# Who builds the diagonal sets of a selective scan, where dt's bias is added, and in which order the scan's inputs are kept

## The chip, the cores and the metric

The kernel runs on one core of a Trainium2 chip. The metric is the device time of one execution in microseconds. The kernel before takes 18330.21 us (median of 3 runs, 18327.27 to 18349.21). One core has five engines with a queue each: PE (TensorE, matmuls into PSUM), DVE (VectorE), ACT (ScalarE), POOL (GpSimd) and SP (SyncE, which only issues transfers here). They work in parallel and wait for each other on semaphores.

## The reference

Four images of 64 x 64 pixels with 128 channels go through four layers. Layers 0 and 1 are the ones that the change touches. Each projects to 256 channels, convolves, and then runs four selective scans over the 4096 pixels in four directions (by rows, by columns, and both backwards):

```
delta = softplus(dt_raw + dt_bias)                 # 256 channels x 4096 pixels
def step(h, inp):                                  # h: 256 channels x 16 states
    u_i, d_i, b_i, c_i = inp
    dA = exp(d_i[..., None] * A)
    h = h * dA + (d_i * u_i)[..., None] * b_i[:, None, :]
    y = einsum('gdn,gn->gd', h, c_i)
    return h, y
```

In layer 0 the four directions share delta, B and C; in layer 1 each direction has its own weights, so its own delta, B and C. Layer 2 is an additive attention, and the ends of layers 2 and 3 are routed experts; none of that changes.

## The kernel before, in words

For each image the program does: front of layer 0 (norm, projection, convolution), its scans, its back; the same for layer 1; then the attention. A tail over all images follows. Barriers stand between these stages, so each scan stage begins and ends on its own. There are 8 scan stages, 4 of layer 0 and 4 of layer 1.

**One iteration.** A scan stage has 32 iterations: 4 directions (k = 0 to 3) times 8 chunks of 512 pixels. In layer 0 the direction changes fastest, and a new delta, B and C come every fourth iteration. In layer 1 one direction is done for its 8 chunks, then the next, and a new delta, B and C come in every iteration. An iteration has 16 steps n = 0 to 15. A step covers 2 tiles of 128 x 512, which the code calls a pair: 16 steps x 2 tiles x 128 rows are the 256 channels x 16 states.

**One step** passes through four engines:

- ACT (`decays`, L529) makes two tiles exp(A delta), two steps ahead; 6 such tiles are kept (NA).
- PE (`Pe.inputs`, L383) multiplies du (turned, pixels on partitions) by diagonal matrices that hold B, and so gets (delta u) B in PSUM, one step ahead; two PSUM areas alternate (`b_pair`). It waits until the scans of two steps earlier are done.
- DVE (`scan`, L609) runs the recurrence on both tiles into H, of which 4 steps' worth are kept (NHS).
- POOL (`weigh`, L711) multiplies both tiles by C into G (6 steps' worth), and PE (`ysum`, L405) sums over the states, one or two steps later (the table LAG says which).

**Once in a while** other work stands between the steps. The *diagonal set* of one state n is four 128 x 64 blocks, each a mask (`pair`, or `anti` for backward directions of layer 1) times a column of B. `built` says at which step a set is made: set n - 2 at step n, and sets 14 and 15 at steps 0 and 1. `by_pool` says who makes it: ACT with four small instructions (L468), or POOL with one (L699). In layer 1 POOL makes 6 of 16 sets (0, 1, 9, 13, 14, 15), in layer 0 none but in the first iteration of a stage.

For the next delta: at step 12 PE multiplies the pixels by `wx` (`xproj`, L333), at 13 ACT copies the rows to SBUF (`copy_rows`, L455), at 14 PE multiplies the dt rows by `wdt` (`dt`, L350), at 15 and 0 ACT takes |x| and relu(x) of dt plus its bias (`abs_relu`, L481 and L482, one half of the channels each), at 1 to 3 come exp, log and square, on POOL `small` (L668, after step 3), on DVE a max and an add (L589 after step 6, L594 after step 7). At step 1 PE turns B (`turn_b`, L341), which waits for `abs_relu`.

For the next iteration POOL multiplies delta by u after step 6 (`Pool.inputs`: L689 as two instructions, L681 as four for the column directions of layer 1). It writes du in blocks of 64 pixels in which the two halves of the chunk alternate, so that one 128-column transpose on PE brings pixel block j of both halves onto partitions 0 to 63 and 64 to 127. PE does 8 such transposes at step 10 (`turn_du`, L360), ACT copies them at step 11 (L506).

On DVE, layer 1 saves each pair's last column as the next chunk's start (`keep_state`, L623), one reduction a step after the first scan of the next step; `keep_y` (L638, L634) adds an iteration's sums to the image at step 3.

All engines issue in the order that their `run` method writes; nothing is scheduled by a planner.

## Time and profile before

| | us |
|---|---|
| median of 3 runs | 18330.21 |
| profiled execution | 18316.22 |
| its span | 18314.5 |
| PE busy | 14934.4 (82%) |
| ACT busy | 13849.4 (76%) |
| DVE busy | 12320.7 (67%) |
| POOL busy | 11188.3 (61%) |

The shares are means over very different stages: in a scan stage all four engines work nearly all the time, while in the attention POOL does almost nothing and ACT is the busiest. So the shares of the whole span say little about the scans, and windows within a scan stage are read instead. In the first image the scans of layer 0 run from about 140 to 1440 us, those of layer 1 from about 1640 to 3115 us. In lists of groups "busy" of neighbouring instructions overlaps a little: an instruction's printed duration includes its start-up, which lies under the end of the one before. What an instruction costs its engine is the distance between two starts. Matmuls in fp32 show as two records each; transposes as one.

### The profile page before, as it was taken

To read this page: it belongs to the slowest core of one execution; us is meant where nothing else is said; L and a number is where in the kernel's file an instruction comes from. 1 tells how busy PE (TensorE), PEld (TensorE's weight loads), DVE (VectorE), ACT (ScalarE), POOL (GpSimd) and SP (SyncE) were. 2 spreads that over 40 slices of the span, in tenths; PEclk is the share of its full clock that TensorE was granted. 3 is DMA by queue.
4 is the path that set the end of the run, shared out by engine and by line. 5 is a ranking of instruction groups with operands and counts; after the bars stand their busy time and mean duration, and the time that the engine had idled before them with its cause. 6 is when DMAs were issued, how large, how long until landed. Compare 5 with 4: busy or idle time off the path is not lost. (4 is left out here: it accounts for less than half of the span.)

```text
span 18314.5 us, 706197 instructions
## 1 busy us (share of the span) xinstructions
PE 14934.4 (82%) x316868; PEld 8018.6 (44%) x316868; DVE 12320.7 (67%) x13376; ACT 13849.4 (76%) x23399; POOL 11188.3 (61%) x5861
## 2 busy tenths in 40 slices
PE   8888988777888898777888898877788888877777
PEld 4554554223554455323455455422355445532333
DVE  8997998103998899411899799810399889941133
ACT  5775887996775788799577688799677578879933
POOL 7995998001996999300699599800299699930000
PEclk9999999888999999988999999988899999998877
DMA  1121222000221222000112122200022122200033
GB/s 54 61 63 50 72 73 59 1 1 24 62 62 47 70 73 73 23 1 1 56 61 62 50 73 73 59 1 1 25 62 62 47 70 73 73 23 1 1 120 125
DMA packets 490166, 908.52 MB, mean 50 GB/s; under 512 B 87345, under 2 KB 94145, under 8 KB 483537
## 3 DMA queue, kind: packets, MB, share of 16 engines
q1 hardware_dynamic: 487120, 863.20, 15.7%
q8 instruction: 2487, 40.75, 0.9%
q14 instruction: 559, 4.57, 0.1%
HBM read 656.29 MB, written 38.80 MB: 38 GB/s over the span
## 5 line engine op out<-in xcount | busy, mean ns | idle before, releaser
L711 POOL TENSOR_TENSOR arena<-xT,arena 128x1024 f32<-128x1024 f32 x4096 | 9804.8, 2534 | 95.6 <-DVE xT L609 88.7
L609 DVE TENSOR_TENSOR_SCAN xT<-arena,ps 128x512 f32<-128x512 f32 x7168 | 8615.7, 1264 | 262.2 <-ACT arena L529 76.8
L529 ACT ACTIVATE arena<-arena,na 128x512 f32<-128x512 f32 x8192 | 5780.3, 718 | 2405.1 <-DVE xT L609 2308.3
L383 PEld LDWEIGHTS ps<-arena 64*64 64x64 f32 x262144 | 4372.7, 138 | 3962.0 <-DVE xT L609 2423.3
L383 PE MATMUL ps<-arena 64*64 64x64 f32 x262144 | 4944.7, 225 | 1074.0 <-DVE xT L609 992.3
L405 PE MATMUL ps<-arena,pair 128*64 128x512 f32 x16384 | 4339.0, 627 | 237.3 <-POOL arena L711 232.3
L1209 ACT ACTIVATE arena<-V,arena 128x1536 f32<-128x1536 f32 (+42 forms) x3072 | 4099.9, 1428 | 82.2 <-PE ps L1171 81.4
L1171 PE MATMUL ps<-arena,w2pick 128*32 128x512 f32 (+3 forms) x18432 | 2362.7, 655 | 1216.6 <-ACT arena L1199 746.3
L1234 DVE COPY arena<-ps 128x512 f32<-128x512 f32 (+2 forms) x576 | 356.6, 644 | 3603.8 <-PE ps L1147 3603.8
L1259 POOL TENSOR_SCALAR_AFFINE_SELECT arena<-arena 128x128 f32<-128x128 f32 x128 | 37.4, 292 | 4479.6 <-ACT arena L1199 4479.6
L1171 PEld LDWEIGHTS ps<-arena,w2pick 128*32 128x32 f32 x18432 | 585.4, 123 | 2797.1 <-issue 1213.5
L405 PEld LDWEIGHTS ps<-arena,pair 128*64 128x64 f32 x16384 | 908.5, 137 | 1168.2 <-POOL arena L711 489.6
L609 DVE TENSOR_TENSOR_SCAN xT<-arena,zero,ps 128x512 f32<-128x512 f32 x1024 | 1232.7, 1263 | 148.1 <-ACT arena L529 80.7
L668 POOL TENSOR_TENSOR arena<-arena 128x1024 f32<-128x1024 f32 x160 | 410.6, 2566 | 1246.6 <-ACT arena L499 1246.6
L468 ACT ACTIVATE arena<-pair,arena 128x64 f32<-128x64 f32 x4448 | 1163.0, 334 | 0.0
L468 ACT ACTIVATE arena<-anti,arena 128x64 f32<-128x64 f32 x2560 | 671.6, 333 | 0.0
L1155 PE MATMUL ps<-ypad,arena 128*128 128x129 f32 x4224 | 579.3, 284 | 74.2 <-DVE arena L1234 74.2
L1155 PEld LDWEIGHTS ps<-ypad,arena 128*128 128x128 f32 x4224 | 517.5, 193 | 128.5 <-DVE arena L1234 121.6
L689 POOL TENSOR_TENSOR arena<-arena,V 128x512 f32<-128x512 f32 x384 | 535.6, 1469 | 11.6 <-DVE arena L594 11.6
L878 PE MATMUL ps<-ypad,arena 128*128 128x512 f32 x1152 | 495.8, 592 | 0.0
L638 DVE TENSOR_TENSOR ypad<-ypad,ps 128x1024 f32<-128x1024 f32 x224 | 423.3, 1890 | 42.0 <-PE ps L405 42.0
L699 POOL TENSOR_TENSOR arena<-anti,arena 128x256 f32<-128x256 f32 x384 | 373.9, 974 | 0.0
(220 smaller groups left out, 10065.6 us busy)
## 6 DMA issues: line engine op xcount, KB each, us to landing
arena<-c_rows_dram SPq DMA_DIRECT2D x4096, 128.0 KB, 2.9
arena<-arena SPq DMA_DIRECT2D x640, 256.0 KB
arena<-in_u_dram SPq DMA_DIRECT2D x64, 1024.0 KB, 7.4
residual_dram<-xT SPq DMA_DIRECT2D x10, 2048.0 KB, 6.3
xT<-residual_dram SPq DMA_DIRECT2D x48, 256.0 KB, 5.0
xT<-in_xT_dram SPq DMA_DIRECT2D x4, 2048.0 KB, 8.4
xT<-in_xT_dram SPq DMA_DIRECT2D x32, 256.0 KB, 4.8
xT<-residual_dram SPq DMA_DIRECT2D x4, 2048.0 KB, 7.7
```

Of the source, the lines that this page charges most:

```text
L383: m = e.matmul(b[HP * x:HP * x + HP, u, at:at + HP], duT[HP * r:HP * r + HP, it % 2, j, g * HP:g * HP + HP], D[HP * r:HP * r + HP, 2 * q + ...
L405: m = e.matmul(ps[HP * u:HP * u + HP, Y0 + h, :], pair[:, :], G[:, 2 * (i % NGS) + u, :], start=(q == 0), stop=(q == NQ - 1))
L468: i = e.activation(D[:, n, x, :], anti[:, :] if st.turn_b else pair[:, :], ACT.Copy, scale=BTs[:, p % 2, NS * x + n:NS * x + n + 1])
L529: e.activation(decay[:, j % NA, :], turned(d) if st.turn_b else d, ACT.Exp, scale=w["na"][:, st.kw, g, q:q + 1]).then_inc(a_ready, 1)
L609: e.tensor_tensor_scan(H[:, 2 * (i % NHS) + h, :], decay[:, j % NA, :], b_pair(i)[:, h, :], first, ALU.mult, ALU.add).then_inc(scan_done, 1)
L638: e.tensor_tensor(m, m, y, ALU.add).then_inc(evac, 1)
L689: i = e.tensor_tensor(o, d, u, ALU.mult)
L711: e.tensor_tensor(G[:, 2 * (i % NGS):2 * (i % NGS) + 2, :], H[:, 2 * (i % NHS):2 * (i % NHS) + 2, :], c.to_broadcast([P, 2, T]), ALU.mult) ...
L878: m = e.matmul(ps[:, 6 + c % 2, :], diag[:, tap, :], padv[:, 0, a:a + ROWS, tap % 3:tap % 3 + W], start=(tap == 0), stop=(tap == 8))
L1155: o = e.matmul(ps[:, 6, 0:P + 1], scoresT[:, (z % 4) * T + y * P:(z % 4) * T + y * P + P], tok[:, 4 * z + y, :], start=(z == 0 and y == 0) ...
L1171: m = e.matmul(ps[32 * c:32 * c + 32, x, 0:n], w2pick[:, u, :], tanh[(4 * u + c) % NT][:, x * T:x * T + n], start=(u == 0), stop=(u == 3))
L1209: e.activation(tanh[(4 * u + c) % NT][:, 0:n], a_g[:, a.off:a.off + n], ACT.Tanh, bias=f_bias[:, f:f + 1]).then_inc(th_done, 1)
```

## The change

Five edits, told as what the code now does:

1. `by_pool`: in layer 1 POOL makes only sets 0 and 15; ACT makes the other 14 (before 10).
2. dt's bias is one more row of `wdt`, multiplied by a row of ones: XR grows from 40 to 41, `wx` gets a column of zeros, and `copy_rows` adds 1.0 to that row by a bias operand (`one_row`). `abs_relu` therefore needs no bias per half, and takes both halves with one Abs and one Relu of 128 x 1024, at step 0.
3. `keep_state` of layer 1 saves two pairs with one reduction of 128 x 4, at every second step.
4. `Pool.inputs` writes du in the order of time. It takes both channel halves in one instruction of 128 x 1024; only the column directions of layer 1 need two (128 x 512 each).
5. `turn_du` no longer transposes 128 x 128: it makes 16 plain matmuls of a 128 x 64 piece of du as weights with the identity, two of them (r = 0, 1) into the two halves of the partitions.

```
-            return n % 2 == 1 if p == 0 else ly == 1 and n in (0, 1, 9, 13, 14, 15)
+            return n % 2 == 1 if p == 0 else ly == 1 and n in (0, 15)
...
                 for j in range(4):
                     for h in range(2):
-                        m = e.transpose(ps[:, M0 + j // 2, (j % 2) * 2 * P + h * P:(j % 2) * 2 * P + h * P + P],
-                                        du[:, h, j * P:j * P + P], ident[:, :])
+                        for r in range(2):
+                            at = 2 * P * r + HP * j
+                            m = e.matmul(ps[HP * r:HP * r + HP, M0 + j // 2, (j % 2) * 2 * P + h * P:(j % 2) * 2 * P + h * P + P],
+                                         du[:, h, at:at + HP], ident[:, :], start=True, stop=True)
...
-                e.activation(cr[0:CR + XR, :], ps[0:CR + XR, M0, 0:T // 2], ACT.Copy).then_inc(cr_done, 1)
+                e.activation(cr[0:CR + XR, :], ps[0:CR + XR, M0, 0:T // 2], ACT.Identity, bias=one_row[0:CR + XR, :]).then_inc(cr_done, 1)
...
-                if h == 0 and p >= 2:
+                if p >= 2:
                     e.wait_ge(rep_done, 64 * (p - 1))
-                raw = ps[:, M0:M0 + 2, T // 2 * h:T // 2 * h + T // 2]
-                e.activation(tmp[:, h, :].rearrange("p (r t) -> p r t", r=2), raw, ACT.Abs, bias=bias)
-                e.activation(delta[:, p % 2, h, :].rearrange("p (r t) -> p r t", r=2), raw, ACT.Relu, bias=bias).then_inc(ar_done, 1)
+                raw = ps[:, M0:M0 + 2, :].rearrange("p r (h t) -> p h r t", h=2)
+                e.activation(tmp[:, :, :].rearrange("p h (r t) -> p h r t", r=2), raw, ACT.Abs)
+                e.activation(delta[:, p % 2].rearrange("p h (r t) -> p h r t", r=2), raw, ACT.Relu).then_inc(ar_done, 1)
...
                         if late and n == 0:
-                            s.abs_relu(ly, late, 1)
+                            s.abs_relu(late)
...
-                        if prep and n == 15:
-                            s.abs_relu(ly, prep, 0)
...
-                if st.last or ly == 0:
+                if st.last or ly == 0 or n % 2 == 0:
                     return
                 e.wait_ge(scan_done, 2 * i + 2)
-                x = 2 * (i % NHS)
-                e.tensor_reduce(carry[:, 0, 2 * n:2 * n + 2], H[:, x:x + 2, T - 1:T],
+                x = 2 * (i % NHS) - 2
+                e.tensor_reduce(carry[:, 0, 2 * n - 2:2 * n + 2], H[:, x:x + 4, T - 1:T],
...
-                for h in range(2):
-                    u = order(ly, st.k % 2, st.nat, h)
-                    d = delta[:, st.p % 2, h, :]
-                    o = blocks(du[:, h, :])
...
+                d, o = delta[:, st.p % 2], du[:, :, :]
+                if ly == 1 and st.k % 2:
+                    for h in range(2):
+                        i = e.tensor_tensor(o[:, h, :].rearrange("p (g w h) -> p g w h", g=2, w=16),
+                                            d[:, h, :].rearrange("p (g w h) -> p g w h", g=2, w=16), order(1, 1, st.nat, h), ALU.mult)
+                else:
+                    u = V[:, :, st.nat * T:st.nat * T + T]
...
+                    i = e.tensor_tensor(o, d, u, ALU.mult)
+                i.then_inc(du_done, 1)
```

How this moves the order on three engines. POOL, one iteration of layer 1, direction 0, before (L711 `weigh`, L699 a diagonal set, L668 `small`, L689 du):

```order
L668 TENSOR_TENSOR arena<-arena 128x1024
L699 TENSOR_TENSOR arena<-pair,arena 128x256
L711 TENSOR_TENSOR arena<-xT,arena 128x1024 x3
L689 TENSOR_TENSOR arena<-arena,V 128x2x4x64 x2
L711 TENSOR_TENSOR arena<-xT,arena 128x1024 x5
L699 TENSOR_TENSOR arena<-pair,arena 128x256
L711 TENSOR_TENSOR arena<-xT,arena 128x1024 x4
L699 TENSOR_TENSOR arena<-pair,arena 128x256
L711 TENSOR_TENSOR arena<-xT,arena 128x1024
L699 TENSOR_TENSOR arena<-pair,arena 128x256
L711 TENSOR_TENSOR arena<-xT,arena 128x1024
L699 TENSOR_TENSOR arena<-pair,arena 128x256
```

The same after the change (L706 `weigh`, L694 a set, L663 `small`, L684 du):

```order
L663 TENSOR_TENSOR arena<-arena 128x1024
L706 TENSOR_TENSOR arena<-xT,arena 128x1024 x3
L684 TENSOR_TENSOR arena<-arena,V 128x1024
L706 TENSOR_TENSOR arena<-xT,arena 128x1024 x11
L694 TENSOR_TENSOR arena<-pair,arena 128x256
L706 TENSOR_TENSOR arena<-xT,arena 128x1024
L694 TENSOR_TENSOR arena<-pair,arena 128x256
```

Four of six sets are gone from POOL, and du is one instruction.

ACT around the turn of an iteration in layer 1, before, from step 13 to step 1 (L529 decays, L468 a set, L455 `copy_rows`, L481 and L482 `abs_relu`, L487 exp):

```order
L529 ACTIVATE arena<-arena,na 128x512 x2
L455 ACTIVATE arena<-ps 104x256
L468 ACTIVATE arena<-pair,arena 128x64 x4
L529 ACTIVATE arena<-arena,na 128x512 x2
L468 ACTIVATE arena<-pair,arena 128x64 x4
L529 ACTIVATE arena<-arena,na 128x512 x2
L481 ACTIVATE arena<-ps,dtb 128x512
L482 ACTIVATE arena<-ps,dtb 128x512
L529 ACTIVATE arena<-arena,na 128x512 x2
L481 ACTIVATE arena<-ps,dtb 128x512
L482 ACTIVATE arena<-ps,dtb 128x512
```

After (L527 decays, L467 a set, L454 `copy_rows`, L479 and L480 `abs_relu`):

```order
L527 ACTIVATE arena<-arena,na 128x512 x2
L454 ACTIVATE arena<-ps,one_row 105x256
L467 ACTIVATE arena<-pair,arena 128x64 x4
L527 ACTIVATE arena<-arena,na 128x512 x2
L467 ACTIVATE arena<-pair,arena 128x64 x4
L527 ACTIVATE arena<-arena,na 128x512 x2
L467 ACTIVATE arena<-pair,arena 128x64 x4
L527 ACTIVATE arena<-arena,na 128x512 x2
L479 ACTIVATE arena<-ps 128x1024
L480 ACTIVATE arena<-ps 128x1024
L467 ACTIVATE arena<-pair,arena 128x64 x4
```

A set now stands at steps 15 and 0 too, and all of `abs_relu` at step 0, in two longer instructions.

PE at steps 9 to 12 of layer 1, before (L383 inputs, L405 `ysum`, L360 `turn_du`, L333 `xproj`; here a matmul is counted once):

```order
L405 MATMUL ps<-arena,pair 64x512 x2
L383 MATMUL ps<-arena 64x64 x32
L360 MATMUL ps<-ident,arena 128x128 x8
L383 MATMUL ps<-arena 64x64 x32
L405 MATMUL ps<-arena,pair 64x512 x4
L383 MATMUL ps<-arena 64x64 x32
L333 MATMUL ps<-V,wx 40x256 x4
```

After (L382 inputs, L404 `ysum`, L359 `turn_du`, L330 `xproj`):

```order
L404 MATMUL ps<-arena,pair 64x512 x2
L382 MATMUL ps<-arena 64x64 x32
L359 MATMUL ps<-ident,arena 64x128 x16
L382 MATMUL ps<-arena 64x64 x32
L404 MATMUL ps<-arena,pair 64x512 x4
L382 MATMUL ps<-arena 64x64 x32
L330 MATMUL ps<-V,wx 41x256 x4
```

Nothing moves on PE; the 8 transposes become 16 matmuls.

## Rows read from the trace of the kernel before

**Rows 1.** Windows (both layers): stretch, us; PE, PEld, DVE, ACT, POOL busy; clock; DMA.
```profile
150.00:1440.00 1290.00, 1149.20 (x35024) 692.90 (x35024) 1268.36 (x1064) 923.18 (x2005) 1286.38 (x578) 0.97 0.20 61
1640.00:3070.00 1430.00, 1250.68 (x35090) 728.36 (x35086) 1330.47 (x1535) 1171.94 (x2573) 1418.26 (x803) 0.97 0.26 73
```

**Rows 2.** Waits in layer 1's stage: who waited for whom, us, times, longest.
```profile
DVE ps L589 <- POOL arena L668: 38.7, 24, 2.6
DVE xT L609 <- PE ps L383: 19.8, 32, 9.5
```

**Rows 3.** Timeline of POOL, layer 1, row and column directions: start, us, instruction.
```profile
1752.68 2.43 POOL L668 TENSOR_TENSOR arena<-arena 128x1024 f32<-128x1024 f32 x1
1755.01 0.68 POOL L699 TENSOR_TENSOR arena<-pair,arena 128x256 f32<-128x256 f32 x1
1755.58 7.06 POOL L711 TENSOR_TENSOR arena<-xT,arena 128x1024 f32<-128x1024 f32 x3
1762.54 2.56 POOL L689 TENSOR_TENSOR arena<-arena,V 128x512 f32<-128x512 f32 x2
1764.99 11.77 POOL L711 TENSOR_TENSOR arena<-xT,arena 128x1024 f32<-128x1024 f32 x5
...
1798.16 2.45 POOL L668 TENSOR_TENSOR arena<-arena 128x1024 f32<-128x1024 f32 x1
...
1989.97 3.56 POOL L681 TENSOR_TENSOR arena<-arena,V 128x256 f32<-128x256 f32 x4
1993.23 2.62 POOL L711 TENSOR_TENSOR arena<-xT,arena 128x1024 f32<-128x1024 f32 x1
...
2221.65 3.67 POOL L681 TENSOR_TENSOR arena<-arena,V 128x256 f32<-128x256 f32 x4
```

**Rows 4.** Timeline of POOL in layer 0, du of a column direction.
```profile
893.96 3.17 POOL L689 TENSOR_TENSOR arena<-arena,V 128x512 f32<-128x512 f32 x2
896.98 30.43 POOL L711 TENSOR_TENSOR arena<-xT,arena 128x1024 f32<-128x1024 f32 x13
```

**Rows 5.** Timeline of DVE: layer 0 (first three rows), then layer 1.
```profile
811.81 29.40 DVE L609 TENSOR_TENSOR_SCAN xT<-arena,ps 128x512 f32<-128x512 f32 x25 [0.51 <-issue]
841.12 1.20 DVE L638 TENSOR_TENSOR ypad<-ypad,ps 128x1024 f32<-128x1024 f32 x1
...
3034.53 0.13 DVE L623 TENSOR_REDUCE arena<-xT 128x2 f32<-128x2 f32 x1
3034.58 2.44 DVE L609 TENSOR_TENSOR_SCAN xT<-arena,ps 128x512 f32<-128x512 f32 x2
```

**Rows 6.** The group of `keep_y`'s additions: count, busy us, mean ns, idle before.
```profile
L638 DVE TENSOR_TENSOR ypad<-ypad,ps 128x1024 f32<-128x1024 f32 x224 | 423.3, 1890 | 42.0 <-PE ps L405 42.0
```

**Rows 7.** Timeline of ACT, layer 1.
```profile
2604.61 0.68 ACT L482 ACTIVATE arena<-ps,dtb 128x512 f32<-128x512 f32 x1
2605.18 1.33 ACT L529 ACTIVATE arena<-arena,na 128x512 f32<-128x512 f32 x2
...
2608.91 1.04 ACT L487 ACTIVATE arena<-arena 128x1024 f32<-128x1024 f32 x1
...
2618.11 1.05 ACT L468 ACTIVATE arena<-anti,arena 128x64 f32<-128x64 f32 x4
```

**Rows 8.** Timeline of PE, layer 1, steps 11 to 14 of one iteration.
```profile
2597.80 1.06 PE L333 MATMUL ps<-V,wx 128*40 128x256 f32 x8
2598.80 1.16 PE L383 MATMUL ps<-arena 64*64 64x64 f32 x64
2599.89 1.94 PE L405 MATMUL ps<-arena,pair 128*64 128x512 f32 x8
2601.76 1.16 PE L383 MATMUL ps<-arena 64*64 64x64 f32 x64
2602.85 1.13 PE L350 MATMUL ps<-arena,wdt 8*128 8x256 f32 x8
```

**Rows 9.** Timeline of PE, layer 0, the transposes of du at step 10.
```profile
859.71 1.09 PE L360 MATMUL ps<-ident,arena 128*128 128x128 f32 x8
```

More of the change, by code:

```diff
@@ L27 @@
 ROWS = T // W
-XR = 40
+XR = 41
 HP = P // 2
@@ L470, in diagonal, with abs_relu @@
                 i.then_inc(d_act, 1)
-            def abs_relu(s, ly, st, h):
+            def abs_relu(s, st):
                 e, p = s.e, st.p
-                bias = lay[ly]["dtb"][:, st.kw, h:h + 1]
                 e.wait_ge(dt_done, p + 1)
-                if h == 0 and p:
+                if p:
                     e.wait_ge(delta_done, p)
-                if h == 0 and p >= 2:
+                if p >= 2:
                     e.wait_ge(rep_done, 64 * (p - 1))
-                raw = ps[:, M0:M0 + 2, T // 2 * h:T // 2 * h + T // 2]
-                e.activation(tmp[:, h, :].rearrange("p (r t) -> p r t", r=2), raw, ACT.Abs, bias=bias)
-                e.activation(delta[:, p % 2, h, :].rearrange("p (r t) -> p r t", r=2), raw, ACT.Relu, bias=bias).then_inc(ar_done, 1)
+                raw = ps[:, M0:M0 + 2, :].rearrange("p r (h t) -> p h r t", h=2)
+                e.activation(tmp[:, :, :].rearrange("p h (r t) -> p h r t", r=2), raw, ACT.Abs)
+                e.activation(delta[:, p % 2].rearrange("p h (r t) -> p h r t", r=2), raw, ACT.Relu).then_inc(ar_done, 1)
             def exp(s, st):
                 e, p = s.e, st.p
-                e.wait_ge(ar_done, 2 * p + 2)
+                e.wait_ge(ar_done, p + 1)
                 e.activation(tmp[:, :, :], tmp[:, :, :], ACT.Exp, scale=-1.0).then_inc(ex_done, 1)
@@ L534, in run @@
                 s.copy_rows(its[0])
-                s.abs_relu(ly, its[0], 0)
-                s.abs_relu(ly, its[0], 1)
+                s.abs_relu(its[0])
                 s.copy_b(its[0])
@@ L549, in run @@
                     s.copy_rows(its[1])
-                    s.abs_relu(ly, its[1], 0)
                 for st in its:
@@ L614, in saved @@
                 it, n = i // NS, i % NS
-                return sum(NS for x in s.its[:it] if not x.last) + (0 if s.its[it].last else n + 1)
+                return sum(s.kept for x in s.its[:it] if not x.last) + (0 if s.its[it].last else (n + 1 if s.kept == NS else n // 2 + 1))
             def keep_state(s, ly, st, n):
                 e, i = s.e, st.it * NS + n
-                if st.last or ly == 0:
+                if st.last or ly == 0 or n % 2 == 0:
                     return
                 e.wait_ge(scan_done, 2 * i + 2)
-                x = 2 * (i % NHS)
-                e.tensor_reduce(carry[:, 0, 2 * n:2 * n + 2], H[:, x:x + 2, T - 1:T],
+                x = 2 * (i % NHS) - 2
+                e.tensor_reduce(carry[:, 0, 2 * n - 2:2 * n + 2], H[:, x:x + 4, T - 1:T],
                                 axis=mybir.AxisListType.X, op=ALU.add).then_inc(carried, 1)
@@ L674, in inputs @@
                     e.wait_ge(dut_ps, it)
-                for h in range(2):
-                    u = order(ly, st.k % 2, st.nat, h)
-                    d = delta[:, st.p % 2, h, :]
-                    o = blocks(du[:, h, :])
-                    if len(u.shape) == 4:
-                        for r in range(2):
-                            i = e.tensor_tensor(o[:, :, r, :].rearrange("p j (w h) -> p j w h", w=4),
-                                                d[:, 2 * P * r:2 * P * r + 2 * P].rearrange("p (j w h) -> p j w h", j=4, w=4),
-                                                u[:, r].rearrange("p (j w) h -> p j w h", j=4), ALU.mult)
-                    else:
-                        u = u.rearrange("p (r j t) -> p r j t", r=2, j=4) if len(u.shape) == 2 else u.rearrange("p (r j) t -> p r j t", r=2)
-                        o, d = o.rearrange("p j r t -> p r j t"), d.rearrange("p (r j t) -> p r j t", r=2, j=4)
-                        if ly == 0 and st.back:
-                            u = u[:, ::-1, ::-1, ::-1]
-                        i = e.tensor_tensor(o, d, u, ALU.mult)
-                    i.then_inc(du_done, 1)
+                d, o = delta[:, st.p % 2], du[:, :, :]
[5 more added lines that the diff above has]
+                    u = V[:, :, st.nat * T:st.nat * T + T]
+                    if st.k % 2:
+                        u = V[:, :, :].rearrange("p s (h w) -> p s w h", w=W)[:, :, st.nat * ROWS:st.nat * ROWS + ROWS, :]
+                        d, o = d.rearrange("p s (a b) -> p s a b", a=ROWS), o.rearrange("p s (a b) -> p s a b", a=ROWS)
+                        if ly == 0 and st.back:
+                            u = u[:, :, ::-1, ::-1]
+                    elif ly == 0 and st.back:
+                        u = u[:, :, ::-1]
+                    i = e.tensor_tensor(o, d, u, ALU.mult)
+                i.then_inc(du_done, 1)
             def diagonal(s, ly, st, n):
@@ L1673, in _ @@
             for ly, w in enumerate(lay):
-                for name in ("win", "cw", "cb", "wx", "dtb", "na", "dd", "lw", "lb", "wo"):
+                for name in ("win", "cw", "cb", "wx", "na", "dd", "lw", "lb", "wo"):
                     e.dma_start(w[name][:], t[f"{name}{ly}"]).then_inc(s_w, 16)
```

30 lines of the change are left out of this document (17 added, 13 removed).

## The prediction, made before the run

> **What bounds the kernel now.** I read the page first: its shares (ACT 76%, POOL 61%) are means over unlike stages, and its chain of waits ends in the tail and the attention, which the change does not touch. So I took windows inside a scan stage of each layer. The reader is to see there that POOL works 1418 of 1430 us in layer 1 and 1286 of 1290 us in layer 0, while DVE works 93% and 98% of the time [rows 1]. Then the waits of layer 1: DVE waits most for POOL's `small` (38.7 us in one stage), and 19.8 us for PE, of which 9.5 at the start [rows 2]. Last the timeline of POOL, to count an iteration of layer 1 from distances between starts [rows 3]: a `weigh` is (1762.54 - 1755.58)/3 = 2.32 us, a diagonal set 0.58 (1755.01 to 1755.58), `small` 2.33, du 2.45 in a row direction and 3.26 in a column direction (1989.97 to 1993.23). In a row direction 16 x 2.32 + 6 x 0.58 + 2.33 + 2.45 = 45.4 us, and from one `small` to the next it is 1798.16 - 1752.68 = 45.5 us. In a column direction five iterations take 2221.65 - 1989.97, or 46.3 us each. So POOL has no gap, and it alone sets the pace of layer 1: 45.9 us an iteration in the mean. DVE needs less: 32 scans at (841.12 - 811.81)/25 = 1.172 us are 37.5 [rows 5], 16 reductions at 0.05 (3034.53 to 3034.58) are 0.8, the two softplus operations some 2.3 (1024 elements each, like the `keep_y` row of 1.20), `keep_y` itself about 1.1 in row directions and, as its mean over both kinds is 1.89 us [rows 6], about 2.3 in column directions: 41.7 or 42.9. It has about 3.5 us to lose, and its waits are that slack.
>
> **The change part by part.** I count for layer 1 31 iterations in each of 4 stages (124), since the first iteration's sets are made otherwise, and for layer 0 128.
>
> *Sets moved from POOL to ACT.* POOL loses 4 x 0.58 = 2.3 us an iteration of layer 1. That lies on the path, all of it, until another engine is late.
>
> *du in one instruction.* Row directions: 1024 elements at `weigh`'s 2.32 instead of 2.45 saves 0.13 (at least 0). Column directions of layer 1, now two of 512: layer 0's pair of that kind costs 896.98 - 893.96 = 3.02 [rows 4], so I take 3.0 against 3.26 (bounds 2.45 and 3.26). POOL's new iteration is 45.5 - 2.3 - 0.1 = 43.1 or 46.3 - 2.3 - 0.3 = 43.7 us: 43.4 in the mean, 2.5 less.
>
> *Reductions halved.* 8 x 0.05 = 0.4 us less on DVE, if 128 x 4 costs what 128 x 2 costs (bounds 0.4 less and 0: two more columns each). DVE's new work is 41.3 or 42.5 us. The saving is worth something only where DVE becomes the late one. The carry is saved one step later at most and read a whole iteration later, so no wait ends on it.
>
> *ACT.* It works 82% of layer 1's window [rows 1], 37.6 us an iteration. Four sets more at 1.05 add 4.2 [rows 7]. `abs_relu` was four instructions at 0.57 (2604.61 to 2605.18), now two of 1024 elements at the 1.04 of exp: 0.2 less. The bias row costs `copy_rows` nothing that shows (one column of weights more, one row more of 104), since an instruction's time goes by the columns it streams. ACT comes to 41.6 us, 96% of 43.4. That has no gap to spare at the turn of the iteration: at step 0 stand decays (1.3), Abs and Relu (2.1) and a set (1.05), where DVE takes 2.4; steps 1 to 3 add exp, log, square. ACT is allowed to be up to about 3.4 us behind before DVE waits (two scans of two tiles, minus the 1.3 it needs), and by step 2 it is behind by about 3. PE's `turn_b` at step 1 waits for `abs_relu`, and behind it on PE stand `ysum` and the inputs of step 3, for which DVE waits. I take 0.3 us an iteration for this (bounds 0 and 1.3).
>
> *The turning of du.* This cost no row shows. Before, 8 transposes of 128 columns take 1.09 us at step 10 [rows 9]. Now 16 matmuls, two records each, 32 records, with 128 columns of the identity moving. From below: the `xproj` row has 8 records of 256 columns in 1.00 us (2597.80 to 2598.80) [rows 8], 0.49 ns for a column and record, so 32 x 128 x 0.49 = 2.0 us. From above: if each record costs what a transpose does, 32 x 0.136 = 4.4 us. From far below: no more than now, 1.1 us. I take 2.0, because `xproj` and `ysum` (8 records of 512 columns in 1.87 us, 0.46 ns) are of the same kind and agree. So PE gets 1.0 us more an iteration in both layers.
>
> The Trainium skill speaks against this edit: Perfetto Trace Analysis, section "Transposes", says a logical transpose should be issued as a transpose and not as a standard matmul. By that rule the edit costs PE something; by my rows it is 1.0 us, so rule and rows point the same way and only the place decides whether it shows.
>
> Where does that 1.0 us lie? PE is busy 89% in layer 0 and 87% in layer 1 [rows 1]. A step costs it 1.09 for the inputs and 0.94 for `ysum` [rows 8]; DVE needs 2.35 to 2.4. With two PSUM areas PE may be about 1.3 us late before DVE waits. At steps 10 to 14 of layer 1 there come 2.0 (turning), 1.0 (`xproj`; for its strided reading in column directions I allow 0.8 more, which no row here shows) and 1.1 (`dt`) beside 5 x 2.03, so 14.3 or 15.1 us against DVE's 11.9. LAG puts no `ysum` at steps 10, 12 and 14 and two at 11, 13 and 15. Stepping through this order with those durations, and DVE at 2.38 us a step, the inputs of step 13 come 0.25 us late, those of step 15 0.3 and those of the next step 1 again 0.3: some 0.8 us reach DVE in row directions, and 1.8 in column directions. Row directions: DVE 41.3 + 0.8 = 42.1, under POOL's 43.1, hidden. Column directions: 42.5 + 1.8 = 44.3, over POOL's 43.7. With ACT's 0.3 on top layer 1 runs at 43.4 or 44.7, 44.1 in the mean, 1.8 us less than 45.9. Times 124: -223 us.
>
> In layer 0 nothing leaves POOL but the du savings, and DVE has only (1290 - 1268)/32 = 0.7 us an iteration idle. At step 10 the inputs of step 12 now begin 1.0 us later; these are still in time by about 0.3 us; but two `ysum` follow (LAG), then the inputs of step 13, which come about 0.35 us late for DVE, and in every fourth iteration `xproj` and `dt` add to it. I take +0.25 us for 128 iterations: +32 us (bounds -0.15, when only du's saving shows, and +1.0). Start of the stages: two instructions less of `abs_relu` and similar, -4 us.
>
> **Sum.** -223 + 32 - 4 = -195 us. The profiled execution took 18316.22 us, so 18121; the median of the runs shown is 14 us above the profiled one, so 18135 us.
>
> **The rivals.**
>
> A, *POOL alone goes on setting the pace.* The turning of du costs little more than now, or the PSUM areas and H's four steps swallow it. For it: before, DVE's waits changed nothing, since POOL never ran dry. Against it: both slacks are now used at once. Layer 1 gives -2.5 x 124 = -310, layer 0 -0.15 x 128 = -19, start -4: 18316 - 333 + 14 = 17997 us.
>
> B, *ACT is late.* It is 96% full by my count, and its work is lumped at steps 0 to 3. If it delays DVE by 1.2 us rather than 0.3, layer 1 runs at 45.0: -112 + 32 - 4 = -84, 18246 us. Against it: before, ACT idles 18% of the window, and the four sets fall at steps that lie apart (3, 11, 15 and 0).
>
> C, *the turning costs as if each record were a transpose*: slower. At 4.4 us instead of 2.0 PE is 2.4 us later at step 10 in every iteration of both layers, and at most 0.3 us of it is hidden: 2.1 x (128 + 124) = 529 us on the forecast, 18664 us. The point from which it decides: 195/252 = 0.8 us more than I take, a turning of 2.8 us or 88 ns a record. For it: weights change with every record pair here, while `xproj` streams 256 columns over each; the weight loads may not hide under 128 columns. Against it: the weights are 64 columns, half of a transpose's.
>
> D, *the change does nothing* is hardly possible in layer 1, since a gap-free engine loses 2.3 us of 45.9.
>
> **How the numbers follow.** My forecast 0.55, A 0.22, B 0.12, C 0.07, and 0.04 for no difference by compensation of the two layers. A measurement of this kernel can tell about 0.2% (37 us) from nothing. Faster: forecast, A and nearly all of B, less a little of the forecast's upper end: 0.87. Within 0.2%: 0.06. Slower: C and a milder form of it, 0.07. The range reaches to A below and past B above: 17990 to 18280 us; the forecast's own is 18050 to 18220.
>
> **What would show it.** In the profile after: POOL's iteration of layer 1 with 43.1 to 43.7 us of work; if its gaps are nil, A holds. A `turn_du` group of 32 records in about 2.0 us; much more is C. DVE's waits for PE near steps 12 to 14 and in layer 0 at step 13; if instead DVE waits mostly for ACT's decays at steps 1 to 3, B. Scan stages of layer 0 should be 1300 us plus some 8, those of layer 1 about 56 us shorter each. The prediction is wrong if layer 1's stage shrinks by less than 25 us, or layer 0's grows by more than 30.

## The result

The changed kernel takes 18230.5 us (median of three runs, 18212.97 to 18245.89) against 18330.21 (18327.27 to 18349.21) for the kernel before: ratio 0.9942, 95% interval 0.992 to 0.9965. It is faster by 100 us, where 195 was forecast. The profiled execution has a span of 18244.1 us, 70 less than before; the two medians are the better measure.

The windows of the scan stages, the kernel after (the second one is 15 us shorter than in [rows 1], since layer 1's stage itself is shorter); columns as in [rows 1]:

```profile
150.00:1440.00 1290.00, 1158.88 (x35212) 711.70 (x35205) 1249.87 (x1045) 911.21 (x1973) 1263.45 (x538) 0.97 0.20 60
1655.00:3070.00 1415.00, 1281.64 (x36470) 767.85 (x36470) 1338.72 (x1327) 1272.93 (x3024) 1371.30 (x651) 0.98 0.27 75
```

In layer 1 POOL now works 97% of the time instead of 99%, ACT 90% instead of 82%, PE 91% instead of 87%. In layer 0 POOL fell from 1286 to 1263 us of the same 1290 and DVE from 1268 to 1250: both stand idle longer than before, so that layer became slower. The end of image 1's layer 0 (its last `keep_y`) moved from 1443.83 to 1462.68 us: +18.85 a stage, where 8 was forecast. Its layer 1 ended at 3090.79 instead of 3113.63, so that stage lost 41.7 us, where 56 was forecast. Times four: +75 - 167 = -92 us. Counted over all four images, from a stage's first `softplus_add` to its last `keep_y`, layer 0 takes 81 us more and layer 1 takes 173 us less: -92 again. The parts outside the scans, which do the same work, took 22 us more in this profiled execution than in the one before, hence its 70; between any two of the profiled executions below these parts differ by up to 38 us, so where a run's time differs by less than that, the stages are looked at as well.

POOL in layer 1 after the change, a row direction (first four rows) and the column direction that goes forward; columns: start, us, instruction, idle before it and what ended that:

```profile
1778.67 2.50 POOL L684 TENSOR_TENSOR arena<-arena,V 128x1024 f32<-128x1024 f32 x1
1780.99 25.81 POOL L706 TENSOR_TENSOR arena<-xT,arena 128x1024 f32<-128x1024 f32 x11
...
1814.76 7.17 POOL L706 TENSOR_TENSOR arena<-xT,arena 128x1024 f32<-128x1024 f32 x3
1821.73 2.54 POOL L684 TENSOR_TENSOR arena<-arena,V 128x1024 f32<-128x1024 f32 x1
...
2239.53 2.38 POOL L706 TENSOR_TENSOR arena<-xT,arena 128x1024 f32<-128x1024 f32 x1 [0.45 <-DVE xT L603]
2242.66 2.38 POOL L706 TENSOR_TENSOR arena<-xT,arena 128x1024 f32<-128x1024 f32 x1 [0.76 <-issue]
2245.50 4.83 POOL L706 TENSOR_TENSOR arena<-xT,arena 128x1024 f32<-128x1024 f32 x2 [0.46 <-DVE xT L603]
```

In the row direction POOL is again without a gap and takes 1821.73 - 1778.67 = 43.06 us for an iteration, against 45.5 in [rows 3]: the forecast said 43.1. In the column direction, where [rows 3] had no gap either, it now stops three times in 6 us, and the trace names DVE's scans for two of the stops.

So the mean per iteration by direction says more than the stage. It is the mean distance between the starts of `softplus_add` (one an iteration in layer 1, one in four in layer 0) over the four images of each run's profiled execution; a stage's first interval is left out, and an interval that crosses into a new direction counts for the new one. Single images differ by up to 0.3 us in layer 0, 0.4 in row directions and 0.8 in column directions. The experiments below stand in the same table:

| us an iteration | layer 0 | rows forward | columns forward | rows back | columns back | mean of layer 1 |
|---|---|---|---|---|---|---|
| before | 40.60 | 45.26 | 46.46 | 45.36 | 46.32 | 45.85 |
| after | 41.29 | 43.08 | 46.33 | 43.27 | 45.15 | 44.48 |
| e1_du_back | 40.65 | 43.02 | 45.50 | 43.32 | 44.73 | 44.16 |
| e2_du_only | 41.26 | 45.14 | 46.86 | 45.17 | 46.11 | 45.83 |
| e3_sets_only | 40.65 | 43.02 | 45.60 | 43.22 | 44.86 | 44.19 |
| e4_turn_twice | 41.19 | 45.26 | 47.08 | 45.33 | 46.30 | 46.00 |
| e5_keep_split | 41.14 | 43.11 | 46.31 | 43.30 | 45.13 | 44.49 |
| e6_combined | 40.75 | 43.00 | 45.61 | 43.17 | 44.76 | 44.15 |
| e7_act_light | 41.34 | 43.02 | 46.41 | 43.20 | 45.15 | 44.47 |
| e8_no_stride | 41.26 | 42.97 | 44.77 | 43.11 | 44.46 | 43.83 |
| e9_sum_later | 40.90 | 43.08 | 46.40 | 43.25 | 45.20 | 44.51 |
| e10_no_pool_sets | 40.70 | 42.44 | 45.37 | 42.72 | 44.51 | 43.78 |
| e11_both | 40.76 | 42.44 | 45.59 | 42.89 | 44.74 | 43.94 |

Row directions came out at 43.1 to 43.3 where 43.4 was forecast. The column direction back gained 1.2 us, the one forward nothing, where both should have come to 44.7. Layer 0 lost 0.69 us, where 0.25 was forecast.

The turning of du itself, PE in layer 0 after the change, and DVE at the same place; [rows 9] is the place before:

```profile
865.11 1.16 PE L382 MATMUL ps<-arena 64*64 64x64 f32 x64 [0.17 <-DVE xT L603]
866.21 1.97 PE L359 MATMUL ps<-ident,arena 128*64 128x128 f32 x32
868.10 1.16 PE L382 MATMUL ps<-arena 64*64 64x64 f32 x64
869.20 1.94 PE L404 MATMUL ps<-arena,pair 128*64 128x512 f32 x8
871.06 2.25 PE L382 MATMUL ps<-arena 64*64 64x64 f32 x128
```

```profile
854.42 17.67 DVE L603 TENSOR_TENSOR_SCAN xT<-arena,ps 128x512 f32<-128x512 f32 x15
872.35 15.33 DVE L603 TENSOR_TENSOR_SCAN xT<-arena,ps 128x512 f32<-128x512 f32 x13 [0.26 <-issue]
```

32 records in 1.97 us: the price was forecast right (2.0). Behind it stand the inputs of step 12 (868.10), two `ysum` (869.20) and the inputs of step 13 (871.06), and DVE, which had run 15 scans without a gap, stops for 0.26 us at the scan that reads them. This is the step that the prediction named, at nearly its size. It is not the only one.

The waits of DVE in one stage of layer 0 (from 200 to 1400 us), after and then before; columns: who waited for whom, us, times, longest. "issue" is time in which the trace names nothing that DVE waited for:

```profile
DVE xT L603 <- issue: 26.4, 72, 0.7
DVE xT L603 <- ACT arena L527: 11.4, 13, 1.3
```

```profile
DVE xT L609 <- issue: 14.2, 34, 0.7
DVE xT L609 <- ACT arena L529: 3.8, 3, 1.3
DVE xT L609 <- PE ps L383: 1.0, 2, 0.5
```

DVE waits 37.8 instead of 19.0 us in this stretch, which is near the 18.85 us by which the stage's end moved. ACT is named for the longest ones, though it works only 71% of this layer's window (911 of 1290 us); rows under e5, and e1, show who it was.

### The profile page after: what moved, and what is told of

The parts are those of the page before. It is cut to its first block and busy times, and to the rows that moved or that the text cites. A ratio compares the mean times of both kernels' runs of the same rounds, so it can differ in the third digit from the quotient of the medians.

```text
span 18244.1 us, 718440 instructions
## 1 busy us (share of the span) xinstructions
PE 15114.1 (83%) x323012; PEld 8258.9 (45%) x323012; DVE 12284.8 (67%) x12480; ACT 14197.4 (78%) x25063; POOL 10888.9 (60%) x5048
## 5 line engine op out<-in xcount | busy, mean ns | idle before, releaser
L706 POOL TENSOR_TENSOR arena<-xT,arena 128x1024 f32<-128x1024 f32 x4096 | 9619.9, 2409 | 277.5 <-DVE xT L603 220.9
L527 ACT ACTIVATE arena<-arena,na 128x512 f32<-128x512 f32 x8192 | 5714.0, 717 | 1958.8 <-DVE xT L603 1924.3
L382 PEld LDWEIGHTS ps<-arena 64*64 64x64 f32 x262144 | 4361.9, 138 | 3895.0 <-DVE xT L603 2421.1
L382 PE MATMUL ps<-arena 64*64 64x64 f32 x262144 | 4926.4, 225 | 1044.2 <-DVE xT L603 957.5
L404 PE MATMUL ps<-arena,pair 128*64 128x512 f32 x16384 | 4299.4, 625 | 22.5 <-POOL arena L706 22.2
L467 ACT ACTIVATE arena<-pair,arena 128x64 f32<-128x64 f32 x5408 | 1417.8, 336 | 0.0
L404 PEld LDWEIGHTS ps<-arena,pair 128*64 128x64 f32 x16384 | 917.4, 137 | 909.3 <-issue 595.2
L663 POOL TENSOR_TENSOR arena<-arena 128x1024 f32<-128x1024 f32 x160 | 385.6, 2410 | 1254.6 <-ACT arena L497 1254.6
L467 ACT ACTIVATE arena<-anti,arena 128x64 f32<-128x64 f32 x3584 | 942.5, 336 | 0.0
L359 PE MATMUL ps<-ident,arena 128*64 128x128 f32 x8192 | 523.1, 280 | 95.7 <-POOL arena L684 85.4
L359 PEld LDWEIGHTS ps<-ident,arena 128*64 128x64 f32 x8192 | 456.6, 139 | 117.0 <-POOL arena L684 86.2
L684 POOL TENSOR_TENSOR arena<-arena,V 128x1024 f32<-128x1024 f32 x192 | 492.6, 2566 | 15.7 <-DVE arena L588 15.6
```

Of the source, the lines that this page charges most:

```text
L359: m = e.matmul(ps[HP * r:HP * r + HP, M0 + j // 2, (j % 2) * 2 * P + h * P:(j % 2) * 2 * P + h * P + P], du[:, h, at:at + HP], ident[:, :] ...
L382: m = e.matmul(b[HP * x:HP * x + HP, u, at:at + HP], duT[HP * r:HP * r + HP, it % 2, j, g * HP:g * HP + HP], D[HP * r:HP * r + HP, 2 * q + ...
L404: m = e.matmul(ps[HP * u:HP * u + HP, Y0 + h, :], pair[:, :], G[:, 2 * (i % NGS) + u, :], start=(q == 0), stop=(q == NQ - 1))
L467: i = e.activation(D[:, n, x, :], anti[:, :] if st.turn_b else pair[:, :], ACT.Copy, scale=BTs[:, p % 2, NS * x + n:NS * x + n + 1])
L527: e.activation(decay[:, j % NA, :], turned(d) if st.turn_b else d, ACT.Exp, scale=w["na"][:, st.kw, g, q:q + 1]).then_inc(a_ready, 1)
L684: i = e.tensor_tensor(o, d, u, ALU.mult)
```

## The experiments

Each ratio is to the kernel before, timed beside the run: 18331.53 us for e1 to e4, 18326.31 for e5 to e8, 18333.25 for e9 to e11. "Less than after" takes the 18230.5 us above; e7 came to the same time (18230.09) beside e5, e6 and e8.

### e1_du_back: after, with the edits of du undone

The kernel after with `Pool.inputs` and `turn_du` as they were before (edits 4 and 5).

```
-                        for r in range(2):
-                            at = 2 * P * r + HP * j
-                            m = e.matmul(ps[HP * r:...], du[:, h, at:at + HP], ident[:, :], start=True, stop=True)
+                        m = e.transpose(ps[:, ...], du[:, h, j * P:j * P + P], ident[:, :])
...
```

> The changed kernel, but du is written in blocks and turned by 8 transposes of 128 columns again (edits 4 and 5 undone). Theory P (the turning of du, +1.0 us of PE an iteration, is what layer 0 lost and what kept layer 1 from its gain): layer 0's stages return to the 1444 us end of before (19 us less each, -75 in all), and layer 1 gains about 0.8 us more an iteration (-100): about 18055 us. Theory A (ACT, with 14 sets, limits layer 1): layer 0 returns all the same, but layer 1 stays as it is after the change: about 18155 us. Theory D (the other edits cost layer 0): layer 0 stays 19 us longer, 18230 us.

Measured: 18119.48 us (18094.72 to 18125.16), ratio 0.9881 (0.9866 to 0.9896). Without the edits of du the kernel is 111 us faster than with them, two thirds of what theory P asks and more than A does. Layer 0 is back at 40.65 us, the value of before (40.60), with ACT's work there as in the kernel after, and from 200 to 1400 us DVE's waits that the trace puts down to ACT's decays are 2.6 us instead of 11.4: they were not ACT's doing.

### e2_du_only: before, with the edits of du

> The kernel before with edits 4 and 5 alone. Theory P: layer 0's stages become 19 us longer each (+75); layer 1 is still POOL-bound by its 6 sets, with 3.5 us of slack for DVE, and gains the 0.1 to 0.3 us of POOL's du (-25), or loses a little where pixels are read by columns: 18370 to 18400 us. Theories A and D, in which the turning is hidden: 18290 to 18315 us.

The diff is the one above, the other way, on the kernel before. Measured: 18396.32 us (18385.97 to 18413.93), ratio 1.0034 (1.0022 to 1.0047). As P expects, the edits of du cost 65 us on their own, all of it in layer 0 (0.66 x 128 = 84 us by the table). The mean of layer 1 stays (45.83 for 45.85): POOL, which still sets the pace of the rows, hides the longer turning there, while forward columns lose 0.4 us and the other directions gain 0.1 to 0.2.

### e3_sets_only: before, with edit 1

```
-            return n % 2 == 1 if p == 0 else ly == 1 and n in (0, 1, 9, 13, 14, 15)
+            return n % 2 == 1 if p == 0 else ly == 1 and n in (0, 15)
```

> The kernel before with edit 1 alone: POOL makes 2 sets in layer 1, ACT 14. Theory P: layer 0 unchanged, layer 1 gains nearly POOL's 2.3 us an iteration, 1.8 to 2.3: -223 to -285, 18045 to 18107 us. Theory A: ACT limits it as after the change, or a little more since its bias work stays: layer 1 gains 1.4 us at most: 18155 us or more.

Measured: 18118.48 us (18113.25 to 18131.49), ratio 0.9882 (0.9867 to 0.9897). One line gives 213 us, the whole gain and more, 11 us short of P's range and far from A's. e1 has the bias row, the merged `abs_relu` and the halved reductions beside it and is not faster (18119.48): edits 2 and 3 are worth nothing that these runs can tell.

### e4_turn_twice: before, with each transpose of du issued twice

This only makes PE's stay at step 10 as long as the 16 matmuls do, and leaves POOL, ACT and the layout of du as before. PE in layer 0 (the kernel after, shown above, has the same 1.89 us from 866.21 to 868.10):

```profile
867.14 1.97 PE L360 MATMUL ps<-ident,arena 128*128 128x128 f32 x16
869.03 1.16 PE L383 MATMUL ps<-arena 64*64 64x64 f32 x64
```

```
-                for j in range(4):
+                for j in (0, 1, 2, 3, 0, 1, 2, 3):
```

> The kernel before, but PE makes each transpose of du twice (the same result written again), which adds 8 records and about 1.03 us to PE at step 10 and nothing anywhere else. Theory P: it does what the matmuls do: layer 0's stages 19 us longer each (+75), layer 1 a little (0 to +40): 18405 to 18450 us. If PE's extra time at step 10 is hidden: 18330 us. If it is a longer start of the matmuls' results or their order and not PE's time, this is also 18330 us.

Measured: 18403.79 us (18396.55 to 18419.82), ratio 1.0039 (1.0026 to 1.0053): +72 us, as e2, at P's lower end. Layer 0 goes to 41.19, and the column direction forward of layer 1 to 47.08. So 0.9 us of PE at this place (1.89 us from start to start for about 1.0), and nothing else, makes the loss of e2: in layer 0 some 0.6 us of it reaches DVE in every iteration, though PE works only 90% of that layer.

The Trainium skill, Perfetto Trace Analysis, section "Transposes", asks for a transpose and not a standard matmul where the operation is a transpose. By that rule edit 5 should cost time, and the runs agree: 65 us alone (e2) and 111 us with the sets moved (e1 against after).

### e5_keep_split: after, with `keep_y` in two halves

PE waits for DVE where an iteration's `ysum` may not start before `keep_y` has read the sum. After that wait its clock was low. The windows of the kernel after around such a wait in layer 0 (us, PE busy, granted clock, DMA share, GB/s), and PE's rows in it:

```profile
886.00:891.00 5.00, 1.73 (x68) 0.96 0.22 65
891.30:896.00 4.70, 4.70 (x104) 0.50 0.19 57
899.00:905.00 6.00, 6.00 (x206) 1.00 0.16 49
```

```profile
891.20 1.99 PE L382 MATMUL ps<-arena 64*64 64x64 f32 x64 [3.48 <-DVE xT L603]
893.12 1.97 PE L404 MATMUL ps<-arena,pair 128*64 128x512 f32 x4
895.02 1.99 PE L382 MATMUL ps<-arena 64*64 64x64 f32 x64
896.94 2.16 PE L404 MATMUL ps<-arena,pair 128*64 128x512 f32 x8
899.03 1.16 PE L382 MATMUL ps<-arena 64*64 64x64 f32 x64
```

```profile
889.88 5.95 DVE L603 TENSOR_TENSOR_SCAN xT<-arena,ps 128x512 f32<-128x512 f32 x5
897.13 2.45 DVE L603 TENSOR_TENSOR_SCAN xT<-arena,ps 128x512 f32<-128x512 f32 x2 [1.30 <-ACT arena L527]
900.31 4.79 DVE L603 TENSOR_TENSOR_SCAN xT<-arena,ps 128x512 f32<-128x512 f32 x4 [0.73 <-issue]
```

After 3.48 us of idleness the granted clock was 0.50 (1.2 GHz), and the inputs of a step took 1.99 us instead of 1.16, one `ysum` 1.97 instead of 1.08. PE needed 3.8 us a step where DVE needs 2.4, and DVE then waited 1.30 and 0.73 us. The trace puts the first down to ACT's decays, but ACT's row shows them done at 896.60, while PE's inputs that the same scan reads, begun at 895.02, took until 897.01; the scan starts at 897.13. So this wait was for PE:

```profile
895.87 0.73 ACT L527 ACTIVATE arena<-arena,na 128x512 f32<-128x512 f32 x1 [0.45 <-DVE xT L603]
```

The low clock is not new. The kernel before has such waits too, with the inputs behind them slow or not:

```profile
394.68 1.98 PE L383 MATMUL ps<-arena 64*64 64x64 f32 x64 [3.48 <-DVE xT L609]
884.36 1.16 PE L383 MATMUL ps<-arena 64*64 64x64 f32 x64 [3.48 <-DVE xT L609]
```

Between 200 and 1400 us PE waits more than 3 us for DVE's scans 11 times in either kernel; the inputs right behind took longer than 1.16 us 8 times before and 10 times after. In e5 DVE takes one half of `keep_y` at step 2 and the other at step 3.

```
-                        if st.it and n == 3:
-                            s.keep_y(ly, its[st.it - 1])
+                        if st.it and n in (2, 3):
+                            s.keep_y(ly, its[st.it - 1], n - 2)
```

> The changed kernel with keep_y in two halves, one channel half after the first scan of step 2 and the other at step 3, so that PE is left without work for at most some 2.3 us where it was 3.5. Theory C (the turning of du costs twice: directly at steps 11 to 15, and because PE, once its clock has fallen to 1.2 GHz after keep_y's gap, has less time to make up for it): the fall after keep_y disappears, layer 0's stages end about 12 us sooner and column directions of layer 1 get 0.5 us shorter: about 18150 us. If only the direct cost counts: 18230 us, or 20 us more for one instruction more in each of 252 iterations.

Measured: 18198.11 us (18193.36 to 18203.98), ratio 0.9928 (0.9912 to 0.9945), 32 us less than after and than e7, where 80 was hoped for. PE and DVE of this kernel at the same place:

```profile
887.42 1.16 PE L382 MATMUL ps<-arena 64*64 64x64 f32 x64 [2.35 <-DVE xT L603]
888.51 1.86 PE L404 MATMUL ps<-arena,pair 128*64 128x512 f32 x4
890.30 1.95 PE L382 MATMUL ps<-arena 64*64 64x64 f32 x64
892.18 1.94 PE L404 MATMUL ps<-arena,pair 128*64 128x512 f32 x8
```

```profile
892.38 2.45 DVE L603 TENSOR_TENSOR_SCAN xT<-arena,ps 128x512 f32<-128x512 f32 x2 [0.33 <-issue]
895.33 10.65 DVE L603 TENSOR_TENSOR_SCAN xT<-arena,ps 128x512 f32<-128x512 f32 x9 [0.50 <-issue]
```

The idle time is 2.35 us, the slow stretch 3.7 us (888.51 to 892.18) instead of at least 5.7 (891.20 to 896.94), and DVE waits 0.8 instead of 2.0 us. The fall itself did not disappear, as the expectation had it: in the same stretch of 1200 us PE waits 12 times for 2.0 to 2.4 us, and behind 8 of these waits the inputs took 1.98 us or more. Nor do the 32 us show what it costs. Layer 0's mean goes from 41.29 to 41.14, or 19 us over 128 iterations, by less than the images of one kernel differ, layer 1 stays (44.49), and of the 49 us between the two profiled executions 38 lie outside the scans, where the code is the same. The low clock can be a part of the loss in layer 0, a small one; that it is, is not shown.

### e6_combined: after, with du back and both splits

e1 with e5's `keep_y` and with the skip term of each half at a step of its own (6 and 8).

> The changed kernel with du in blocks and 8 transposes again (as e1, 18119 us), keep_y in two halves (as e5), and PE's matmuls for the skip term (L395) at steps 6 and 8, one channel half each, instead of both at step 7, where they take PE 3.7 us in direction 1. Theory P with C: the gains add up, direction 1 comes from 45.8 to about 44.3 us an iteration: about 18030 us. If ACT or POOL set the pace of the column directions: 18120 us.

Measured: 18114.09 us (18109.01 to 18115.92), ratio 0.9882 (0.9865 to 0.9898): the same as e1 and e3, and not the 18030 of the theory behind it. Where PE has 1 us less at step 10, the splits have nothing to give, in forward columns either (45.61 for e1's 45.50).

### e7_act_light: after, with less work on ACT

Four of the 14 sets that ACT makes in layer 1 (1, 9, 13, 14: the ones that the change moved) get one block of four; the other blocks keep earlier values.

```
-                for x in range(4):
+                for x in range(1 if ly == 1 and p and n in (1, 9, 13, 14) else 4):
```

> The changed kernel, but of each of the four moved sets (1, 9, 13, 14 of layer 1) ACT makes only one of four blocks, the other three keep the values of earlier iterations; everything else is as after the change. That takes about 2.8 us of ACT's work from each iteration. Theory P: ACT limits nothing, direction 1 stays at 46.9 us an iteration and direction 3 at 45.1: 18215 to 18235 us. Theory A: the column directions fall by 1 us or more: 18160 us or less.

Measured: 18230.09 us (18216.15 to 18246.87), ratio 0.9943 (0.9926 to 0.9959): to the us the kernel after. ACT works 1199.73 us in the window from 1655 to 3070 instead of 1272.93, some 2.3 us an iteration less, and as P expects this changes nothing: the moved sets make ACT delay nobody, and rival B is wrong by its mechanism though its time (18246) is near. From 1800 to 3000 us the trace puts more of DVE's waits down to ACT's decays here (21.6 us) than in the kernel after (13.6), so that name alone is no sign of ACT being late.

### e8_no_stride: after, with layer 1's columns read as rows

PE in the column direction forward, the kernel after:

```profile
2219.81 3.68 PE L395 MATMUL ps<-V,ypad 128*128 128x512 f32 x4
...
2230.85 1.97 PE L359 MATMUL ps<-ident,arena 128*64 128x128 f32 x32
2232.75 1.16 PE L382 MATMUL ps<-arena 64*64 64x64 f32 x64
2233.84 1.94 PE L404 MATMUL ps<-arena,pair 128*64 128x512 f32 x8
2235.71 1.16 PE L382 MATMUL ps<-arena 64*64 64x64 f32 x64
2236.80 2.00 PE L330 MATMUL ps<-V,wx 128*41 128x256 f32 x8
```

Both rows that read `V` by columns are twice as long as their work: `xproj` takes 2.00 us, in rows it was 1.00 [rows 8], and the skip term 3.68. e8 reads both by rows in the column directions too (the column order of xproj's and the skip term's input is left out).

```
-                kx = st.k % 2 if ly == 1 else 0
+                kx = 0
...
-                        v = order(1, k, c, h)
+                        v = order(1, 0, c, h)
```

> The changed kernel, but in the column directions of layer 1 PE reads the pixels for xproj and for the skip term in the order of rows, which leaves the column order out of both; the same count and size of matmuls. Theory P (in direction 1 PE is the one that sets the pace, since it reads with a stride at half the rate: 2.0 us for xproj and 3.7 for the skip term): direction 1 falls from 46.9 to about 44 us an iteration, direction 3 from 45.1 to about 44.3, layer 0 unchanged: about 18110 us. Theory A: 18230 us.

Measured: 18162.63 us (18151.68 to 18165.45), ratio 0.9909 (0.9893 to 0.9926): 68 us less than after, of the 120 that P expects, where A expects none. The same two rows in it:

```profile
2202.86 1.98 PE L395 MATMUL ps<-V,ypad 128*128 128x512 f32 x4
2218.71 1.06 PE L330 MATMUL ps<-V,wx 128*41 128x256 f32 x8
```

The strided reading costs PE 1.7 and 1.0 us; of these 2.7 us the iteration of the forward columns gets 1.6 back (46.33 to 44.77) and that of the backward ones, which have no skip term, 0.7 of 1.0. The forward columns are the direction that gained nothing from the change: now PE sets its pace, by the strided reads and by the longer turning, without which it takes 45.50 (e1).

### e9_sum_later: after, with one `ysum` of step 11 put off

```
-LAG = (1, 1, 1, 2, 2, 1, 1, 1, 1, 1, 2, 1, 2, 1, 2, 1)
+LAG = (1, 1, 1, 2, 2, 1, 1, 1, 1, 1, 2, 2, 2, 1, 2, 1)
```

> The kernel after, but one ysum pair that PE does in one go at step 11 is put off (LAG of step 11 is 2 instead of 1), so that after the longer turning of du at step 10 only one ysum, not two, stands before the inputs of the next step. Theory P (PE's 1 us at step 10 reaches DVE through the two ysum behind it): the inputs come about 1 us earlier there, layer 0 gets back about half of its loss, 0.3 us an iteration or 40 us, layer 1's column directions as much again or nothing: 18185 us. Theory E (PE's work only shifts: the two ysum then stand before the inputs at step 13 and DVE waits there as long): 18220 to 18240 us.

Measured: 18197.63 us (18177.67 to 18216.07), ratio 0.9927 (0.9911 to 0.9944), 33 us less than after: P rather than E. PE and DVE at step 10 of layer 0:

```profile
861.00 1.97 PE L359 MATMUL ps<-ident,arena 128*64 128x128 f32 x32
862.90 1.16 PE L382 MATMUL ps<-arena 64*64 64x64 f32 x64
863.99 1.08 PE L404 MATMUL ps<-arena,pair 128*64 128x512 f32 x4
865.00 1.16 PE L382 MATMUL ps<-arena 64*64 64x64 f32 x64
```

```profile
859.77 21.17 DVE L603 TENSOR_TENSOR_SCAN xT<-arena,ps 128x512 f32<-128x512 f32 x18
```

One `ysum` follows the turning instead of two, and DVE runs on where it stopped before. Layer 0 goes from 41.29 to 40.90 us, over half of its loss, for no work saved. Layer 1 stays (44.51). A likely reason is that its next steps, with `xproj` in every iteration, have no room for what is put off; that is not shown.

### e10_no_pool_sets and e11_both

e6 without any set on POOL in layer 1 behind the first iteration; e11 has e9's LAG as well.

```
-            return n % 2 == 1 if p == 0 else ly == 1 and n in (0, 15)
+            return n % 2 == 1 if p == 0 else False
```

> The kernel of e6_combined (du back in blocks, keep_y and the skip term in halves), and in layer 1 POOL makes no diagonal set at all after the first iteration; ACT makes all 16. Theory P (POOL alone sets the pace of the row directions at 43.1 us, and ACT has the room): POOL's work falls by 1.2 us, the row directions go to 42.3 to 42.6 us until DVE or PE is the late one, the column directions gain little: 18060 to 18080 us. Theory A (ACT, 90% busy before, is now the late one): no gain or a loss, 18110 to 18150 us.

> The kernel of e10_no_pool_sets with the later ysum of e9_sum_later as well. If both gains are real and independent (P): 18040 to 18060 us. If du's turning is short again, as here, the later ysum has nothing to hide and changes nothing: as e10_no_pool_sets within 15 us. Rival A: 18110 us or more.

Measured: e10 18060.18 us (18053.22 to 18063.53), ratio 0.9852 (0.9835 to 0.9868); e11 18071.24 (18065.42 to 18089.71), ratio 0.9857 (0.984 to 0.9873). Layer 1 of e10:

```profile
1655.00:3070.00 1415.00, 1278.36 (x35802) 743.87 (x35803) 1351.06 (x1373) 1314.12 (x3252) 1351.02 (x635) 0.98 0.27 75
```

POOL works 95% of the time, ACT 93%, DVE 95%: no engine is full any more. The row directions fell from e6's 43.00 and 43.17 us to 42.44 and 42.72, of the 1.2 us taken from POOL some 0.5, as P expects. e10 beats both kernels: 170 us under the changed one, of which 54 are these two sets (e6 to e10). It is e1's gain carried on, and it keeps du as it was. e11 lies 11 us above it, as the expectation allows, though its fastest run (18065.42) is slower than e10's slowest (18063.53): the later `ysum` gains nothing where the turning is short, and may cost a little.

## Why the prediction was right in its sign and half right in its size

*What bounds the kernel.* Right. POOL alone set the pace of layer 1: one line that frees it of 2.3 us an iteration gave 213 us (e3), of a possible 2.3 x 124 = 285.

*Sets moved, row directions.* Right to 0.1 us: 43.06 on POOL's timeline for 43.1.

*The sum itself.* 44.3 and ACT's 0.3 make 44.6 for column directions, not 44.7, so that layer 1 comes to 44.0 in the mean and the forecast to some 12 us more gain than it says. The difference is small beside the miss.

*The turning's price.* Right: 1.97 us for 2.0, taken from `xproj`'s and `ysum`'s rows. Rival C is out. These were the right rows to take: like the 16 matmuls they have 64 weight columns or fewer and write the two halves of the partitions in turn. The skip term, with 128, takes 1.92 us for 4 records of 512 columns in e8 (2202.86 to 2204.78), 0.94 ns a column and record, and would have given 3.8 us.

*Where it lies: this step failed.* The prediction stepped PE through its order once, in row directions and at full clock, and let 0.25 us an iteration through in layer 0 and 1.8 in column directions of layer 1. The runs gave about 0.6 to 0.7 in layer 0 (e1 against after 0.64, e2 against before 0.66, with e4's mere repetition 0.59) and, in forward columns, an iteration of 46.3 instead of 44.7. For layer 0 that is 82 us for 32. One thing is shown to be in the difference: the two `ysum` behind the turning (e9 gets 0.39 us back by moving one). The prediction saw this place, and had it too small. A second is seen in the rows but not priced: behind PE's wait for `keep_y` the clock is low, PE comes late and DVE waits 2.0 us at one such place; e5 gets 0.15 us of layer 0 back, which is within the scatter. The prediction had no low clock in it. With a short turning neither is needed (e6 and e11 gain nothing over e1 and e10); whether the two add up with the long one was not run.

*Column directions of layer 1.* The price of strided reading was allowed for `xproj` (0.8; it was 1.0), but the skip term, L395, was not in the sum at all: 3.68 us at step 7, half of it from the stride, in just the direction that gained nothing. Without the strides of both rows e8 gets 1.56 of the 1.6 us back that were missing there. And POOL was not the only limit in this direction: with the sets moved and the short turning, where POOL would allow 44.0 (46.3 - 2.3), it takes 45.60 (e3).

*ACT.* 0.3 us was allowed for it; by e7 it is nothing. Its work was put at 41.6 us an iteration and is 40.0 (90% of 44.48). The list of DVE's waits before, from 1640 to 3115 us, has ACT's decays second with 24.7 us (7.9 of them at once), which the prediction did not name; e7 shows how little that entry says. *Reductions, bias row:* by e1 and e3 nothing that shows in the time. But `copy_rows` is not free of it: its median went from 0.38 to 0.48 us at the same 256 columns, so that the prediction's reason, time by the columns alone, does not hold there.

*The sum in measured terms.* Layer 1: (44.48 - 45.85) x 124 = -170 for -223. Layer 0: 0.69 x 128 = +88 by the table, +81 by the stages, for +32. The measured 18230.5 us lies 10 us above the top of the forecast's own range (18220) and inside the wide one, toward rival B's time and by another mechanism. That it is inside owes something to the width that was left for B.

What stays open: why the low clock follows most of PE's long waits and not all, what it costs, and how the loss in layer 0 splits between step 13 and the steps behind `keep_y` in every iteration. That the gap of e3 to its possible 285 us (72 us) is PE's in the column directions is likely by e8, but was not tried on e3 itself.

## What to carry to other kernels

An engine at 90% busy has no free microsecond at every place: before adding work to it, step through its order over a whole period, with the slowest direction's durations and a look at where it waits and starts again slowly, and see who is behind it in the queue. A bundle of edits should be timed edit by edit: here one line carried all of the gain and two edits took half of it back. And when a full engine is relieved, the gain ends at the next one by direction, not by mean: rows gained 2.1 to 2.2 of the 2.3 us and forward columns 0.1.

## What the runs showed that was not expected

- Reading matmul columns from `V` at the stride of an image row halves PE's rate: 2.00 against 1.06 us for `xproj`'s 8 records, 3.68 against 1.98 us for the skip term's 4.
- PE's granted clock fell to 0.50 after a wait of 3.48 us for DVE, and was back at 1.00 in the window from 899 on. In the kernel before one wait of 3.48 us had slow inputs behind it (1.98 us at 394.68) and another had not (1.16 at 884.36).
- The engine that a wait is put down to need not be the one: the scan at 897.13 is put down to ACT, whose decay was done at 896.60, while PE's inputs took until 897.01.
- Eight transposes of 128 columns take 1.09 us [rows 9], 16 matmuls that make the same tile 1.97 us, and so do 16 transposes (e4). The 64 weights of each, half as many, are no cheaper to stream over.
- A reduction of 128 x 4 between two scans costs DVE no more than one of 128 x 2: 0.05 us from start to start (2222.98 to 2223.03 in the kernel after, for [rows 5]).
